# A graph network's attention: SyncE fetches one slot of gathered rows in every second group, a load per row

**Profiler page.** One profiled execution on the slowest core, in us unless ns is written; L12 is line 12 of the kernel. 1 busy time (PEld: TensorE's weight loads), 2 busy tenths in 40 slices (PEclk: granted clock), 3 DMA queues, 4 the chain that ended last, 5 costly groups with the idle time before them and its releaser, 6 DMA issues. The chain is left out here.

```text
span 10310.4 us, 130535 instructions
## 1 busy us (share of the span) xinstructions
PE 5654.9 (55%) x34288; PEld 4556.8 (44%) x34288; DVE 5332.4 (52%) x12552; ACT 4632.3 (45%) x8354; POOL 4990.7 (48%) x5192
## 2 busy tenths in 40 slices
PE   3999699735544454554444554554434444444446
PEld 2777566534444444443344444444423333333334
DVE  5888511235555555554555555555534444444445
ACT  2555200145555555553455555555434444444444
POOL 1000100346666666663566666666466666666661
PEclk9999899755555555555555555555555555555557
DMA  2333255133333333332333333333322222222221
GB/s 88 137 138 140 102 190 190 44 89 103 104 101 103 102 103 101 101 108 58 96 99 101 105 104 100 106 101 102 78 66 70 70 70 74 70 74 70 70 75 34
DMA packets 601480, 989.14 MB, mean 96 GB/s; under 512 B 331106, under 2 KB 455043, under 8 KB 561523
## 3 DMA queue, kind: packets, MB, share of 16 engines
q1 hardware_dynamic: 217540, 544.34, 15.3%
q0 software_dynamic: 163760, 357.05, 13.5%
q10 hardware_dynamic: 219648, 81.82, 3.0%
HBM read 758.42 MB, written 224.34 MB: 95 GB/s over the span
## 5 line engine op out<-in xcount | busy, mean ns | idle before, releaser
L650 POOL DMA_INDIRECT arena<-row_table,staged_idx x4992 | 4712.1, 944 | 3030.7 <-issue 1810.6
L1211 PE MATMUL bank<-arena 128*128 128x136 f32 x9984 | 2509.9, 431 | 1609.4 <-DVE acc L1892 753.3
L1211 PEld LDWEIGHTS bank<-arena 128*128 128x128 f32 x9984 | 2219.9, 318 | 1786.5 <-issue 1767.6
L1892 DVE TENSOR_TENSOR acc<-acc,bank 128x136 f32 x4992 | 1477.0, 296 | 2360.6 <-issue 1004.6
L813 ACT ACTIVATE pick_dist<-col,dst_local 128x128 bf16<-128x128 f32 x4992 | 1521.8, 388 | 483.1 <-remote 444.7
L988 PE MATMUL bank<-arena 128*128 128x385 bf16 (+1 forms) x7546 | 1342.5, 327 | 49.5 <-DVE arena L1673 33.0
L988 PEld LDWEIGHTS bank<-arena 128*128 128x128 bf16 x7546 | 711.2, 98 | 476.4 <-DVE arena L1673 33.2
L763 ACT COPY x_mem<-bank 128x384 f32<-128x384 f32 x416 | 198.6, 477 | 1594.0 <-remote 1133.4
L598 POOL TENSOR_TENSOR arena<-acc,node_stat 128x896 f32 x14 | 24.4, 1744 | 1770.5 <-POOLq L610 996.4
L1151 PE MATMUL bank<-ident,x_mem 96*128 96x96 f32 x1664 | 364.4, 374 | 888.1 <-DVE x_mem L1571 461.5
L1879 DVE TENSOR_TENSOR arena<-arena,bank 128x528 f32<-128x528 f32 x1248 | 832.1, 688 | 0.4
(11 more groups left out here) (356 smaller groups left out, 5599.3 us busy)
## 6 DMA issues: line engine op xcount, KB each, us to landing
arena<-dst_rows SPq DMA_DIRECT2D x156, 1024.0 KB
cell_rows<-arena SPq DMA_DIRECT2D x76, 1568.0 KB, 5.2
arena<-cell_rows SPq DMA_DIRECT2D x76, 1568.0 KB, 6.4
arena<-row_table,staged_idx POOLq DMA_INDIRECT x4992
edge_stats<-x_mem ACTq DMA_DIRECT2D x416, 192.0 KB
x_mem<-in_edge_attr SPq DMA_DIRECT2D x208, 192.0 KB
x_mem<-segment_flags SPq DMA_DIRECT2D x416, 96.0 KB
arena<-change_rows SPq DMA_DIRECT2D x312, 64.0 KB
```

Source lines behind the costliest of these rows:

```text
L650: pool.indirect_dma_start(gathered[:, at, :], None, table, bass.IndirectOffsetOnAxis(staged_idx[:, at:at + 1], 0)).then_inc(att_gathered[n ...
L1211: mm = pe.matmul(region(k)[:, 0:ROW], pick[:, k, :], gathered[:, b * GROUP + k, :], start=True, stop=True)
L1892: done = dve.tensor_tensor(row, row, region(m * BATCH + k), ALU.add)
```

**Old kernel.**

- time, median of 3 runs: 10,307.54 us (10,301.58 to 10,315.12)
- profiled execution: time, span: 10,312.2 us, 10,310.4 us
- busy PE, DVE, ACT, POOL: 5,654.9, 5,332.4, 4,632.3, 4,990.7 us
- instructions: 130,535
- L650, GpSimd's gathers: 4,992, 4,712.1 us busy, first at 2,121.9 us, last at 10,097.3 us

**Reference program.**

```python
def _gat_layer(x, src, dst, W_i, a_src_i, a_dst_i, b_i):
    n = x.shape[0]
    h = (x @ W_i).reshape(n, H, C)                 # H = 4 heads, C = 32
    es = jnp.einsum('nhc,hc->nh', h, a_src_i)
    ed = jnp.einsum('nhc,hc->nh', h, a_dst_i)
    e = es[src] + ed[dst]
    e = jnp.where(e > 0, e, NEG_SLOPE * e)
    m = jax.ops.segment_max(e, dst, num_segments=n)
    p = jnp.exp(e - m[dst])
    denom = jax.ops.segment_sum(p, dst, num_segments=n)
    alpha = p / denom[dst]
    msg = alpha[:, :, None] * h[src]
    out = jax.ops.segment_sum(msg, dst, num_segments=n)
    return out.reshape(n, H * C) + b_i

for i in range(3):
    x = jax.nn.elu(_gat_layer(x, src, dst, W[i], att_src[i], att_dst[i], bias[i]))
```

**Patch.** SP takes over one slot of every even group but the first of a layer: the first slot or the last, in turn. It reads 128 indices from a table in HBM that is written once (`slot_src`), and issues one load of one row (544 bytes) for each, 64 while it serves one group and 64 while it serves the next. The even groups' buffer has 33 places; a group lies at places 0 to 31 or 1 to 32, in turn, and the place that is free in between is the one that SP fills. GpSimd leaves that slot out, and those who wait for the gathers count one less and, in VectorE's case, wait for SP's loads too.

```diff
-        gathered = carve(2 * GROUP * ROW).rearrange("p (k w) -> p k w", w=ROW)
+        gathered = carve((2 * GROUP + 1) * ROW).rearrange("p (k w) -> p k w", w=ROW)
...
+        def first_slot(g):
+            return GROUP + 1 if g % 2 else g // 2 % 2
+
+        def ordered_slot(g):
+            return None if g % 2 or g == 0 else (0, GROUP - 1)[g // 2 % 2]
+
+        def landed(g):
+            return sum(GROUP - (ordered_slot(k) is not None) for k in range(g % 2, g + 1, 2))
+
+        def ordered(g):
+            return P * sum(ordered_slot(k) is not None for k in range(g % 4, g + 1, 4))
...
+            sp.wait_ge(pre.rows_gathered, 16 * NB)
+            sp.dma_start(slot_src.rearrange("(k q) e -> q k e", q=P), sd_row[:, :, 0:P]
+                         ).then_inc(pre.dst_stored, 16)
...
+            def tell_rows(g):
+                slot = g * GROUP + ordered_slot(g)
+                sp.dma_start(row_at[:, g // 2 % 2, :], slot_src[slot:slot + 1, :]).then_inc(rows_told, 16)
+
+            def order_rows(n, g, half):
+                G, b = n * NG + g, g // 2 % 2
+                if half == 0:
+                    sp.wait_ge(rows_told, 16 * (n * (PAIRS - 1) + g // 2))
+                    sp.wait_ge(att.summed, (G - 4 + 2 + 1) * NBATCH)
+                at = first_slot(g) + ordered_slot(g)
+                for e in range(half * P // 2, (half + 1) * P // 2, 16):
+                    _, row = nc.values_load_multi_w_load_instructions(
+                        row_at[0:1, b, e:e + 16], engines=[SP_E], min_val=0, max_val=NT * P - 1,
+                        skip_runtime_bounds_check_because=BOUNDED)
+                    for k in range(16):
+                        sp.dma_start(gathered[e + k:e + k + 1, at, :], table[bass.ds(row[k], 1), :]
+                                     ).then_inc(att_ordered[n][b], 16)
...
                 sp.wait_ge(att.dst_scored, n * NG + 1)
                 load_dst(GROUP)
+                tell_rows(2)
+                sp.wait_ge(table_stored, (n + 1) * 16 * NTG)
+                order_rows(n, 2, 0)
                 for it in range(PAIRS - 1):
+                    if it + 2 < PAIRS:
+                        tell_rows(2 * (it + 2))
                     for b in range(2):
                         slot = it * (2 * GROUP) + b * GROUP
                         sp.wait_ge(att.dst_scored, n * NG + it * 2 + b + 2)
                         load_dst(slot + 2 * GROUP)
                         sp.wait_ge(att.used, n * NG + it * 2 + b + 1)
                         load_flags(slot + 2 * GROUP, b)
+                        if b == 0:
+                            order_rows(n, 2 * (it + 1), 1)
+                        elif it + 2 < PAIRS:
+                            order_rows(n, 2 * (it + 2), 0)
                         if n < STATS_LAYERS:
                             for q in range(2):
                                 scan_loads(n, it * 2 + b + 1, q)
...
-                            for k in range(q * ROUND, (q + 1) * ROUND):
-                                at = b * GROUP + k
+                            for at in range(b * (GROUP + 1) + q * ROUND, b * (GROUP + 1) + (q + 1) * ROUND):
+                                k = at - first_slot(g)
+                                if k < 0 or k >= GROUP or k == ordered_slot(g):
+                                    continue
                                 pool.indirect_dma_start(gathered[:, at, :], None, table,
...
-                    dve.wait_ge(att_gathered[n][b], 16 * GROUP + use * (16 * GROUP))
+                    dve.wait_ge(att_gathered[n][b], 16 * landed(2 * use + b))
+                    if ordered_slot(2 * use + b) is not None:
+                        dve.wait_ge(att_ordered[n][use % 2], 16 * ordered(2 * use + b))
```

More of the change, by code:

```diff
@@ L68 @@
 PE_E = mybir.EngineType.PE
+SP_E = mybir.EngineType.SP
 BOUNDED = "tile indices are clamped to the last tile when the table is made"
@@ L99, in build_graph_network @@
     table = nc.dram_tensor("row_table", [NT * P, ROW], F32).ap()
+    slot_src = nc.dram_tensor("slot_src", [NR, P], I32).ap()
     edge_cells = nc.dram_tensor("edge_cells", [NR, 2 * P], F32).ap()
@@ L124, in build_graph_network @@
         DENSE = NT * PW // 2 + 1 + BUFS * BW // 2 + RING * (P + CELLS) // 2 + 2 * P + D + 2
-        ARENA = max(NT * ROW + 2 * GROUP * ROW + GROUP * P + SCRATCH, DENSE)
+        ARENA = max(NT * ROW + (2 * GROUP + 1) * ROW + GROUP * P + SCRATCH, DENSE)
         arena = sb("arena", [P, ARENA])
@@ L201, in build_graph_network @@
         minus_one = sb("minus_one", [P, 1])
+        row_at = sb("row_at", [1, 2, P], I32)
         minus_part = sb("minus_part", [P, 1])
@@ L360, in build_graph_network @@
                           "log_scale scale_rows scale weighted used")
+        att_ordered = [[sem(f"att{n}_ordered{b}") for b in range(2)] for n in range(LAYERS)]
+        rows_told = sem("rows_told")
         att_gathered = [[sem(f"att{n}_gathered{b}") for b in range(2)] for n in range(LAYERS)]
@@ L505, in _ @@
             sp.wait_ge(pre.masks_stored, 16)
-            sp.wait_ge(pre.dst_stored, 32)
+            sp.wait_ge(pre.dst_stored, 48)
             def load_dst(slot):
@@ L642, in _ @@
                     for b in range(2):
+                        g = it * 2 + b
                         pool.wait_ge(att.staged, n * (NG + 1) + it * 2 + b + 1)
@@ L647, in _ @@
                             pool.sem_inc(tick, 1)
-                            for k in range(q * ROUND, (q + 1) * ROUND):
-                                at = b * GROUP + k
+                            for at in range(b * (GROUP + 1) + q * ROUND, b * (GROUP + 1) + (q + 1) * ROUND):
+                                k = at - first_slot(g)
+                                if k < 0 or k >= GROUP or k == ordered_slot(g):
+                                    continue
                                 pool.indirect_dma_start(gathered[:, at, :], None, table,
-                                                        bass.IndirectOffsetOnAxis(staged_idx[:, at:at + 1], 0)
+                                                        bass.IndirectOffsetOnAxis(staged_idx[:, b * GROUP + k:b * GROUP + k + 1], 0)
                                                         ).then_inc(att_gathered[n][b], 16)
@@ L841, in stage @@
                 def stage(b, use, slot):
-                    act.wait_ge(att_gathered[n][b], 16 * GROUP + use * (16 * GROUP))
+                    act.wait_ge(att_gathered[n][b], 16 * landed(2 * use + b))
                     nc.scalar.copy(staged_idx[:, b * GROUP:(b + 1) * GROUP],
@@ L1203, in score_some, with sum_batch @@
                         score_quarter(j, slot)
-                def sum_batch(G, b, m):
+                def sum_batch(G, g, m):
                     if m % (ROUND // BATCH) == 0:
@@ L1210, in sum_batch @@
                     for k in range(m * BATCH, (m + 1) * BATCH):
-                        mm = pe.matmul(region(k)[:, 0:ROW], pick[:, k, :], gathered[:, b * GROUP + k, :],
+                        mm = pe.matmul(region(k)[:, 0:ROW], pick[:, k, :], gathered[:, first_slot(g) + k, :],
                                        start=True, stop=True)
@@ L1219, in pe_group @@
                     for m in range(NBATCH):
-                        sum_batch(G, b, m)
+                        sum_batch(G, g, m)
                         if head and m == 2:
@@ L1498, in _ @@
             dve.wait_ge(pre.changes_stored, 16)
-            dve.wait_ge(pre.dst_stored, 32)
+            dve.wait_ge(pre.dst_stored, 48)
             dve.wait_ge(pre.flags_stored, 32)
@@ L1799, in _, with group_rows @@
                 dve.memset(carry_b[:, :], FAR)
-                def group_rows(b):
-                    return gathered[:, b * GROUP:(b + 1) * GROUP, :]
+                def group_rows(g):
+                    return gathered[:, first_slot(g):first_slot(g) + GROUP, :]
                 def score_edges(head, b, use):
@@ L1808, in score_edges @@
                     then()
-                    dve.wait_ge(att_gathered[n][b], 16 * GROUP + use * (16 * GROUP))
+                    dve.wait_ge(att_gathered[n][b], 16 * landed(2 * use + b))
+                    if ordered_slot(2 * use + b) is not None:
+                        dve.wait_ge(att_ordered[n][use % 2], 16 * ordered(2 * use + b))
                     dve.sem_inc(dve_tick, 1)
                     dve.tensor_tensor(raw[:, :, :], raw[:, :, :],
-                                      group_rows(b)[:, :, AW:ROW].rearrange("p s h -> p h s"), ALU.add)
+                                      group_rows(2 * use + b)[:, :, AW:ROW].rearrange("p s h -> p h s"), ALU.add)
                     then()
@@ L1851, in last_scans, with shift_scores @@
                                            ALU.add, ALU.max).then_inc(att.maxima, 1)
-                def shift_scores(head, b, slot):
+                def shift_scores(head, g, slot):
                     dve.wait_ge(att.max_back, head + 1)
@@ L1859, in shift_scores @@
```

(14 more changed lines are left out.)

**Forecast.** GpSimd's gathers were taken as close to the limit, not alone; of 94 us removed, 7 to 19 us would count, and SP's added loads were expected to fit, giving 10,290 us, between 10,215 and 10,450.

**After the run.** The kernel now needs 14.5% more time.

The changed kernel took 11,798.73 us (8 runs, 11,795.22 to 11,817.93) where the kernel before took 10,308.11 us in the same comparison (8 runs): a ratio of 1.1448, with a 95% interval of 1.1436 to 1.1461. The profiled execution has a span of 11,794.5 us.

A forecast was written before the change was run, and what follows sets the result against it.

The forecast's parts named there:

- What bounds the group: Attention group: GpSimd's 32 gathers fill 40 of 49.5 us, close to the limit but not alone; 59% of rounds wait.
- What the change removes: GpSimd in the attention layers: 75 gathers fewer, 94 us if all counted, of which 7 to 19 us reach the end.
- What SP's loads cost: SP's queue: 64 loads take 29 us, seven others 3 us; 0.27 us more a row for indices and addresses still fits.
- The strongest way to slower: SP's loop: 0.75 us a row makes 51 us, destination rows late, 150 groups lose 1.5 us: 10,530 us; slower had 0.35.
- Where the slot lies: Slot leaves its group's first round; the loop closes through the last, still eight gathers: a fourteenth to a fifth of groups save.

**Why the prediction was wrong.**

The kernel became 14.5% slower because SP, which was to fetch one slot of every second group row by row, needs more time for it than a group lasts: 64 rows took 54 us in the mean, the group grew from about 49 to about 59 us, SP's two longest waits inside the layers fell from 2,873 to 122 us and from 2,065 to 216 us, and SP's queue heads the chain that ended last with 46%. With half of the rows left out the kernel took 10,336 us, and with each load's address fixed when the kernel is built, and the same number of loads, 1.0023 of the time before. The prediction said 10,290 us with an upper end of 10,450 us, and the time was 11,799 us.

- **What bounds the group** was read half right. The prediction saw that GpSimd's 32 gathers (1.25 us each) fill 40 of 49.5 us, but took the waits ahead of 59% of the rounds of eight gathers as a sign that the saving would mostly be lost in waits. With one gather in eight left from the third group of each layer on, the kernel took 8,568 us, though SP's loads stayed, so the gathers are on the loop. By the program's waits, GpSimd's wait for sums is part of the same loop, because those sums had waited for its earlier gathers.
- **What the change removes** was therefore mis-sized. The prediction gave 75 gathers 7 to 19 us, at most 94 us. Left out, with nothing put in their place, they were worth 171 us (a ratio of 0.9834), 2.3 us each: GpSimd's busy time fell by 4,712.1 - 4,642.6 = 69.5 us, and its idle time before gathers by 3,030.7 - 2,927.2 = 103.5 us. Why the idle time fell with it isn't shown.
- **What SP's loads cost** is the step that failed. The prediction took 0.455 us a load from two loads that SP issues after a wait, 29 us for 64, allowed 0.27 us more a row for indices and addresses, 46 us in all, and expected that to fit beside SP's other loads. Free of gathers it does: with one gather in eight, 64 rows with indices and addresses took 31.1 us. But beside a round of gathers many of SP's instructions start only 0.7 or 1.4 us after the one before, and a row is three instructions: 1.25 us in the mean there, 0.45 us elsewhere. So 64 rows took 40 to 78 us, 54 in the mean. The two loads that set the price didn't show this; they belong to a short burst after a wait. A smaller slip is that SP had ten loads a group in the first two layers, 4.1 us in the stretch read, where the prediction counted seven and 3 us.
- **The strongest way to slower**, named in the prediction, was the mechanism that happened: SP's loop outgrows the group, and the destination rows come late. ScalarE's wait for them rose from 192.3 to 2,651.2 us. Its size was off, 51 us a loop and 10,530 us, where the group became about 59 us, because it too took a row's cost as one number (0.75 us), without the gathers; with the index reads it was 0.84 us in the mean.
- **Where the slot lies** was a reason that failed too: it is left out of the first round of its group, and the last round keeps its eight gathers, from which the prediction took it that little of the saving would reach the end. 171 us did reach it, more than the 94 us that all 75 gathers had been given.

The Trainium skill, in "DMA: Bandwidth & Descriptors", section "Issuing engines are not separate DMA queues", says that issuing from several engines saves only the time that the issuing sequencer takes, which is usually small beside the DMA. The runs agree that issue time is what is moved about, and differ on its size: 64 loads of one row kept SP for 40 to 78 us, and one load of 64 rows for 0.49 us. In "Perfetto Trace Analysis", section "What 'DMA-bound' means", it counts a queue that is solid with DMA slices as a bound of its own, apart from the DMA engines. The trace agrees: SP's queue is nearly solid, though with address instructions as well as loads, while the DMA engines move 84 GB/s in the mean, less than the 96 GB/s before.

**What to carry to other kernels.**

Work that is moved to an idle queue has to be priced there beside what will run at the same time: count its instructions, not only its DMAs, and find a row in which that queue issues many in a run while the busy neighbour works. A queue whose waits vanish after a change is the first to suspect as the new bound. Whether an engine's work is on the loop is told by taking a part of it away and timing that, not by the share of its rounds that begin with a wait.

**What the runs showed of the hardware.**

- Beside rounds of GpSimd's gathers, a long run of instructions on SP slows down, register moves too: 40% of the starts come more than 0.5 us after the one before, most of them about 0.7 or 1.4 us, where it is 2% outside the rounds; the mean is 0.41 against 0.15 us. With one gather in eight this is all but gone (31.1 us for 64 rows). What SP and the gathers share isn't shown. One rival was left untested: every run here has its span and clock from a recording, so none shows whether the recording itself slows SP.
- Short bursts on SP are spared: before the change the two loads of the segment flags, nearly all of them inside rounds of gathers, started 0.48 us apart in the mean. In the changed kernel too SP ran free for some 5 us beside a new round before it slowed.
- 64 single-row loads that fit SP's time cost 1.9% of the kernel's time: its ratio to the kernel before is 1.0023 with them and 0.9834 with the slot left out and nothing loaded. Split in two places of SP's program they cost the same (1.0027). One load of 64 neighbouring rows costs 0.3% (0.9861, with an interval that overlaps that of 0.9834).
